# Low parts of kept products and divided queries in layer 0: from VectorE to GpSimd

### What does this kernel compute?

```python
xn = _layernorm(x)                       # x: 1 x 2048 x 256
# linear attention, 16 heads of 16
qp = elu(q) + 1;  kp = elu(k) + 1
attn = (qp @ (kp^T v)) / (qp . sum(kp) + 1e-6)
a = attn @ o_w.T + o_b
# feed-forward with 2:4 sparsity, inner width 1024
h = silu(xn @ w_gate) * (xn @ w_up)
h = h kept where |h| is among the two largest of its group of 4, else 0
x = x + a + h @ w_down
# layer 1: layernorm, attention with 16 heads of 128, mixture of 16 experts
```

### What does the change do?

`kept_lo` (8 calls of four 128x512 subtractions) and `divided_lo` (4 calls of one 128x1024 subtraction) leave VectorE's list and stand in GpSimd's, between the low part of the query weights and those of the key weights. Their operands, their results and the semaphores that they wait for and raise stay the same but for two waits ahead of the first call. The call `dve.wait_ge(y_ps, 0)` was always met; GpSimd waits for `zr_lo` in its place. What is left on VectorE keeps its order.

```diff
--- before.py
+++ after.py
@@ -808,6 +808,18 @@
                     pool.wait_ge(wk_hi, k + 1)
                     nc.gpsimd.tensor_tensor(wkl[k % 2], wkr[k % 2], wkh[k % 2].bitcast(F32), ALU.subtract).then_inc(wk_lo, 1)
 
+                def kept_lo(g):
+                    if g == 0:
+                        pool.wait_ge(mo_ps, 1)
+                        pool.wait_ge(zr_lo, 1)
+                    for k in range(4):
+                        pool.wait_ge(hs_hi, g * 4 + k + 1)
+                        nc.gpsimd.tensor_tensor(hsl[:, k, :], hh[g % 2][:, k, :], hsh[:, k, :].bitcast(F32), ALU.subtract).then_inc(hs_lo, 1)
+
+                def divided_lo(n):
+                    pool.wait_ge(at_hi, n + 1)
+                    nc.gpsimd.tensor_tensor(qpr[:, :, cols(n)], qp[:, :, cols(n)], ath[:].bitcast(F32), ALU.subtract).then_inc(at_lo, 1)
+
                 weights_lo(2)
                 weights_lo(3)
                 weights_lo(4)
@@ -822,7 +834,14 @@
                     output_bias(n)
                 pool.wait_ge(wq_hi, 1)
                 nc.gpsimd.tensor_tensor(wq[1], wqst, wq[0].bitcast(F32), ALU.subtract).then_inc(wq_lo, 1)
+                kept_lo(0)
+                divided_lo(0)
+                for n in range(1, NCH):
+                    kept_lo(2 * n - 1)
+                    kept_lo(2 * n)
+                    divided_lo(n)
                 key_weights_lo(0)
+                kept_lo(2 * L + 1)
                 pool.wait_ge(wk_lo, 2)
                 key_weights_lo(2)
                 key_weights_lo(3)
@@ -914,22 +933,10 @@
                         h = hh[g % 2][:, k, :]
                         nc.vector.scalar_tensor_tensor(h, cnt[:, k, :], lim, h, cmp, ALU.mult).then_inc(hm_rdy, 1)
 
-                def kept_lo(g):
-                    if g == 0:
-                        dve.wait_ge(mo_ps, 1)
-                        dve.wait_ge(y_ps, 0)
-                    for k in range(4):
-                        dve.wait_ge(hs_hi, g * 4 + k + 1)
-                        nc.vector.tensor_tensor(hsl[:, k, :], hh[g % 2][:, k, :], hsh[:, k, :].bitcast(F32), ALU.subtract).then_inc(hs_lo, 1)
-
                 def divide(n):
                     dve.wait_ge(zb_ps, n + 1)
                     a, b = qp[:, :, cols(n)], pair("spread", n)
                     nc.vector.tensor_tensor(a, a, ps[:, b:b + KT, :], ALU.mult).then_inc(at_rdy, 1)
-
-                def divided_lo(n):
-                    dve.wait_ge(at_hi, n + 1)
-                    nc.vector.tensor_tensor(qpr[:, :, cols(n)], qp[:, :, cols(n)], ath[:].bitcast(F32), ALU.subtract).then_inc(at_lo, 1)
 
                 def second_sums(n):
                     dve.wait_ge(y_ps, n * SG + SG)
@@ -1032,13 +1039,11 @@
                 dve.wait_ge(mo_hi, 1)
                 nc.vector.tensor_tensor(mol.rearrange("p k o -> p (k o)"), ps[:, 0, :], moh.rearrange("p k o -> p (k o)").bitcast(F32),
                                         ALU.subtract).then_inc(mo_lo, 1)
-                kept_lo(0)
                 member(0, 6)
                 member(0, 7)
                 compare(1)
                 count(1)
                 divide(0)
-                divided_lo(0)
                 for n in range(1, NCH):
                     g = 2 * n - 1
                     if n >= 2:
@@ -1050,7 +1055,6 @@
                     member(n, 1)
                     if n >= 2:
                         query_lo(n - 2)
-                    kept_lo(g)
                     divide(n)
                     member(n, 2)
                     member(n, 3)
@@ -1059,17 +1063,14 @@
                     keep(2 * n)
                     second_sums(n - 1)
                     member(n, 4)
-                    kept_lo(2 * n)
                     second_scale(n - 1)
                     member(n, 5)
-                    divided_lo(n)
                     member(n, 6)
                     member(n, 7)
                 g = 2 * NCH - 1
                 compare(g)
                 count(g)
                 keep(g)
-                kept_lo(g)
                 turned_lo(L - 1)
                 dve.wait_ge(wk_hi, 2)
                 dve.wait_ge(wk_lo, 1)
```

### What did one profiled run look like?

The page is one execution under the profiler, slowest core; times in us unless marked ns, Lnnn a source line. Parts: engine busy times, 40 slices in busy tenths (PEclk is TensorE's granted clock), DMA queues, the critical chain, the costliest instruction groups (busy, mean ns, idle before and its releaser), DMA issues.

```text
span 607.7 us, 9551 instructions; the slowest of 8 cores (595.5 to 607.7 us)
## 1 busy us (share of the span) xinstructions
PE 574.9 (95%) x3686; PEld 520.5 (86%) x3686; DVE 345.8 (57%) x716; ACT 292.4 (48%) x553; POOL 121.5 (20%) x67
## 2 busy tenths in 40 slices
PE   3999898999999899688999999999999999999998
PEld 3888687798798788687799999998989999999997
DVE  5944158868748759767644444555544444433464
ACT  2766233326326425547435544444444444576572
POOL 0165900000000000111921100000000000099881
PEclk9988687888778989979999999999999999999999
DMA  8322000000001000101501100000000001167871
GB/s 185 137 86 70 5 1 0 1 2 4 1 0 40 2 0 23 52 5 36 129 0 36 36 1 2 2 1 0 1 1 12 26 1 53 53 172 184 248 189 33
DMA packets 13902, 27.78 MB, mean 46 GB/s; under 512 B 2449, under 2 KB 7074, under 8 KB 13858
## 3 DMA queue, kind: packets, MB, share of 16 engines
q1 hardware_dynamic: 13858, 27.18, 16.1%
HBM read 26.63 MB, written 0.28 MB: 44 GB/s over the span
## 4 chain that ended last, share of the span: by engine, by line
PE 42%; POOL 4%; DMA 3%; DVE 1%; ACT 1%; issue 0%; SPq 0%; DVEq 0%; ACTq 0%; POOLq 0%
PE ps L1368 16%; PE ps L1338 15%; PE ps L1356 5%; DMA cst<-ctab 3%; PE ps L1450 2%; POOL w0l L1655 2%; PE ps L1460 2%; POOL acc_r L1655 1%; PE ps L1376 1%; DMA estg<-in_wo 1%; PE ps L1414 1%; ACT w0h L1553 0%; DVE mx L1662 0%; PE ps L1342 0%; SPq L1290 0%
## 5 line engine op out<-in xcount | busy, mean ns | idle before, releaser
L1662 DVE TENSOR_REDUCE mx<-ps 128x1 f32<-128x1024 f32 (+7 forms) x48 | 42.5, 910 | 104.4 <-PE ps L1338 100.3
L1368 PE MATMUL ps<-room_r,w0h 128*128 128x256 f32 x272 | 78.2, 288 | 0.0
L1368 PE MATMUL ps<-room_r,w0l 128*128 128x256 f32 x272 | 76.9, 283 | 0.0
L1368 PE MATMUL ps<-acc_r,w0h 128*128 128x256 f32 x272 | 76.9, 283 | 0.0
L1655 POOL TENSOR_TENSOR w0l<-estg,w0h 128x1024 fp32r<-128x1024 f32 (+1 forms) x14 | 29.7, 2133 | 223.8 <-ACT w0h L1553 223.8
L1526 ACT ACTIVATE w0h<-ps 128x512 fp32r<-128x512 f32 x68 | 37.3, 596 | 60.9 <-PE ps L1356 60.8
L407 PE MATMUL ps<-w0h,room_r 128*128 128x256 f32 x256 | 53.6, 307 | 9.1 <-DVE room_r L923 9.1
L1519 ACT ACTIVATE qp_f<-ps,nb 128x1024 f32<-128x1024 f32 (+7 forms) x48 | 41.1, 862 | 41.8 <-DVE nb L1672 33.7
L387 PE MATMUL ps<-xTh,w0h 128*128 128x512 f32 x128 | 56.9, 445 | 3.7 <-DVE w0l L955 2.6
L387 PE MATMUL ps<-xTl,w0h 128*128 128x512 f32 x128 | 55.8, 436 | 0.0
L387 PE MATMUL ps<-xTh,w0l 128*128 128x512 f32 x128 | 55.5, 434 | 0.0
(11 more groups left out here) (283 smaller groups left out, 1515.7 us busy)
## 6 DMA issues: line engine op xcount, KB each, us to landing
qp_f<-in_wexp SPq DMA_DIRECT2D x16, 384.0 KB, 5.5
estg<-in_wexp SPq DMA_DIRECT2D x9, 384.0 KB, 4.2
room_f<-in_w SPq DMA_DIRECT2D x6, 512.0 KB, 3.5
estg<-in_wv SPq DMA_DIRECT2D x4, 512.0 KB, 8.4
estg<-in_wo SPq DMA_DIRECT2D x4, 512.0 KB, 3.9
acc_f<-in_x SPq DMA_DIRECT2D x3, 512.0 KB, 10.9
room_f<-in_w SPq DMA_DIRECT2D x4, 256.0 KB, 6.4
ksum_f<-in_wk SPq DMA_DIRECT2D x2, 512.0 KB, 4.7
```

The costliest lines, as they stand in the source:

```text
L1368: e = nc.tensor.matmul(ps[:, 6 + u % 2, 0:D], pt[a][:, t, :], xn[b][:, t - at, :], start=t == at and k == 0, stop=t == at + j and k == 2)
L1662: nc.vector.tensor_reduce(mx[:, i % 2, x:x + 1], flat(a, b), AX.X, ALU.max).then_inc(mx_rdy, 1)
```

### What were the times without the change?

| | |
|---|---|
| median time | 611.77 us |
| profiled execution, slowest core, span | 607.7 us |
| TensorE busy | 574.9 us (95%) |
| VectorE busy | 345.8 us (57%) |
| ScalarE busy | 292.4 us (48%) |
| GpSimd busy | 121.5 us (20%) |

### What was expected?

TensorE was taken to set the time in the down products' stage. Terms 1.4 + 2.5 - 2.1 gave about +1.8 us, small waits and contention about cancelling, cut to +1.0 by the clock: 612.8 us, range 610.0 to 616.0.

### Faster or slower?

The edit hardly moved the run time (+0.35%).

The kernel went from a median of 610.95 us to 614.03 us (22 executions of each); the ratio is 1.0035, 95% interval 1.0023 to 1.0047. That is slower by 0.35%, +2.1 us by the ratio, with an interval of +1.4 to +2.9 us. The medians are over all executions, those in which one die ran at a lower clock are left out of every ratio here, and where such an execution was the profiled one, rows are taken from a core whose granted clock was not lowered (0.933 to 0.937 in the mean).

What follows compares the result with a forecast made beforehand.

Steps and rivals of the forecast that it cites:

- That only two places count: Down products: low parts end a TensorE wait only before the first and last down group; elsewhere they only fill slack.
- The first place: Before the first down group: GpSimd's four low parts, one slowed, end at 101.7 against 100.3, +1.4 us.
- The last place: Before the last down group: GpSimd's four low parts, one slowed, end at 262.2 against 259.7, +2.5 us.
- The earlier chain: Ahead of the last down group: ScalarE's waits for nb (1.28 us) and a weight load (0.86 us) go, -2.1 us.
- Small waits: TensorE's smaller waits: VectorE without about 27 us of work gives perhaps -0.5 us; contention takes about as much back.
- The clock that would hide part of it: Behind a longer TensorE wait: a better clock hides part of the loss, taking about +1.8 us to +1.0 us.
- the case called likeliest: Whole kernel: time within 0.5% of before, chance 0.62.

### Why the time came out slightly slower, and where the prediction held and missed

**The main cause.** The change slows the kernel by 0.35% (+2.1 us, interval 1.4 to 2.9) because in two places of layer 0 TensorE stands still until a group of four kept low parts is there, and at both GpSimd delivers later than VectorE did. TensorE's wait before the first down group rose from 2.69 to 3.92 us, before the last from 6.40 to 7.66 us. With these two groups put back on VectorE, and the other ten moved calls left on GpSimd, the waits were 2.69 and 4.16 us and the kernel was faster than the one before (ratio 0.9952, 0.9936 to 0.9967). With only these two groups moved it was 0.73% slower. The rest of the move is a gain that the two groups outweigh.

The sum of TensorE's five waits in this stage puts the kernel and its variants in the order of their times. The fifth column takes the clock in as well: it is the time from the start of the first wait to the next product behind the last group for which TensorE waits (at 274.93 before, 277.16 after), against before. The change in time is the ratio's, times 610.8 us:

| on GpSimd | first wait, us | last wait, us | all five, against before | whole stretch, against before | change in time, us (95%) |
|---|---|---|---|---|---|
| nothing moved (before) | 2.69 | 6.40 | 0 | 0 | 0 |
| all 12 calls (the change) | 3.92 | 7.66 | +2.67 | +1.82 | +2.1 (1.4 to 2.9) |
| all but the first and last group | 2.69 | 4.16 | -2.04 | -2.40 | -2.9 (-3.9 to -2.0) |
| first and last group only | 3.90 | 9.23 | +4.27 | +4.28 | +4.5 (+3.4 to +5.6) |
| all but the last group | 3.92 | 4.14 | -0.85 | -0.39 | -0.2 (-2.1 to +1.6) |
| all 12, VectorE's key weight subtraction later | 3.92 | 6.57 | +1.55 | +1.31 | +1.3 (+0.5 to +2.1) |

Each row is one core of one execution. The whole stretch differs by up to 3.3 us between the cores of one execution, so the order and the signs are evidence, and agreement to some tenths of a us is not.

**That only two places count: right.** The prediction said that low parts end a wait of TensorE at the first and the last down group only and fill slack elsewhere. In the trace after, these are the only matmuls that wait for GpSimd in this stage, and moving the other ten calls alone lengthened neither wait.

**The first place, +1.4 us forecast: right within 0.2 us, measured +1.23.** The forecast was GpSimd's four parts (5.1 us) from the first high part on, one of them slowed by 0.9 us. GpSimd began right behind the first high part, as forecast, and one of the four parts was held up: it took 2.05 us, and the group 5.73 us.

**The last place, +2.5 us forecast for the group: too small, measured +3.5** (7.66 us of waiting with the group on GpSimd, 4.14 us with it alone back on VectorE). The mis-sized term is contention: the forecast let one part be slowed, and two were. The four took 6.92 us: two at 1.27, one at 2.14 us beside VectorE's `keep` products, one at 2.36 us beside VectorE's 1.21 us subtraction of key weights. In full: the group is 4.4 us longer than VectorE's 2.49 us, 2.6 us of it by four undisturbed parts (4 x 1.27 = 5.1) and 1.8 by the two hold-ups, and GpSimd starts 0.9 us sooner than VectorE could (255.56 against 256.49): 3.5 us. The forecast had 0.9 us for the hold-ups. With the key weight subtraction moved behind, the group took 5.82 us and the wait fell by 1.09 us.

**The earlier chain, -2.1 us forecast: right on the slowest core, measured -2.35 us in the timeline and -2.24 us in TensorE's last wait** with the first and the last group on VectorE. ScalarE's two waits, 1.28 us for nb and 0.86 us for the weight load, both went there. The size hangs on the core, though. The wait for nb was 1.27 or 1.28 us on all six cores before and is gone on all. The wait for the weight load was between nothing and 1.19 us before, and one core still had 0.36 us after the change; where there had been none, TensorE's last wait fell by 1.5 us (5.70 to about 4.15).

**Small waits, -0.5 us and as much back by contention: the gain is not shown, the loss is 0.4 us.** The forecast took the gain from about 27 us of work off VectorE; the moved calls were 24.9 us. The wait at the second query product of the loop fell from 2.56 to 2.34 us on the slowest cores, but other cores had 2.33 us before as well. The one for a gate bank rose from 0.27 to 0.67 us (0.26 or 0.27 to at least 0.65 on all cores of like clock), since VectorE's tiny `tensor_scalar` (128x4) ahead of that product took 0.68 us beside a GpSimd subtraction and 0.17 us before. Below is that stretch after the change, VectorE and then GpSimd:

```profile
238.25 0.68 DVE L865 TENSOR_SCALAR rstd<-mv 128x4 f32<-128x4 f32 x1
238.85 0.68 DVE L909 TENSOR_TENSOR room_f<-sg_f,ps 128x512 f32<-128x512 f32 x1
...
234.24 5.90 POOL L817 TENSOR_TENSOR room_r<-hh_f,room_r 128x512 fp32r<-128x512 f32 x4 [19.07 <-ACT room_r L631]
```

**The clock that would hide part of it, -0.8 us forecast: about 0.6 us came back, but not for the reason given as far as the runs show.** The prediction took its sum of +1.8 us down to +1.0 because longer waits might be followed by a better clock. Between the two places the granted clock is the same in the mean, 0.87 of full speed (2.4 GHz). Behind the last wait it is not. The rows, by windows (span, PE, PEld, DVE, ACT, POOL busy, granted clock, DMA share, GB/s), are for each kernel the stretch between the places, the first 5 us behind the last wait, and all the time from the end of that wait to TensorE's next one. The kernel before:

```profile
110.00:262.00 152.00, 141.86 (x766) 124.65 (x765) 113.92 (x202) 72.73 (x122) 2.39 (x1) 0.87 0.05 12
...
259.84:264.84 5.00, 5.00 (x23) 5.00 (x24) 4.58 (x7) 2.91 (x6) 1.95 (x1) 0.50 0.01 3
...
259.84:274.93 15.09, 13.93 (x84) 13.26 (x85) 9.56 (x22) 7.06 (x14) 2.38 (x1) 0.83 0.02 5
```

The kernel after:

```profile
110.00:262.00 152.00, 141.06 (x761) 123.35 (x760) 99.41 (x173) 73.19 (x122) 53.44 (x33) 0.87 0.05 12
...
262.63:267.63 5.00, 5.00 (x27) 5.00 (x28) 0.00 (x0) 0.00 (x0) 2.19 (x1) 0.60 0.01 3
...
262.63:277.16 14.53, 13.36 (x85) 12.70 (x85) 4.99 (x15) 4.16 (x8) 2.19 (x1) 0.86 0.04 8
```

Behind the last wait TensorE ran at 0.50 of full speed (its lower level, 1.2 GHz) for the first 5 us before the change and at 0.60 in the mean after it, and the same products took 14.53 us where they had taken 15.09. All eight cores after (14.12 to 14.60 us) were quicker here than the six cores before (15.09 to 15.48). A longer wait is not shown to be the reason: with only the first and the last group on GpSimd the last wait was 9.23 us, and the stretch behind it took 15.31 us and began at 0.50 again; with these two back on VectorE the wait was 4.16 us and the stretch took 14.79; with VectorE's key weight subtraction later it took 14.16 to 15.33 us on the eight cores of one execution. What sets it stays open, so that the term came near its forecast is in part luck.

**The sum.** On the slowest cores the terms measured are +1.2 for the first place, +3.5 for the last group, -2.2 for the earlier chain, +0.2 for the small waits and -0.6 behind the last wait: +2.1 us. That this is the ratio's figure to a tenth is chance, since the cores differ by more. The forecast of +1.0 us was half of that, and nearly all it lacked is the second hold-up of GpSimd in the last group. The median of 614.03 us lies in the range of 610.0 to 616.0, 1.2 us above the 612.8 forecast, which started from 611.77 where the median before is now 610.95; the case called likeliest, within 0.5%, is what happened.

### What carries over to other kernels?

Before work goes from a fast engine to an idle slower one, look call by call at who waits for the result. Calls that only fill slack can go, and relieving the fast engine may shorten the chain behind it (here 2.24 us); calls on which TensorE waits should stay (here 2 of 12 cost 4.5 us). Time GpSimd's part with what VectorE runs beside it at that moment, every instruction of it, not with GpSimd's duration alone.

### What did the runs show of the hardware?

In the places shown here, a VectorE instruction with two inputs in SBUF and a subtraction of GpSimd in SBUF didn't share: one waited for the other. GpSimd's 128x512 float32 subtraction took 1.27 us beside VectorE instructions with a PSUM input, 2.14 us when it came up during two-SBUF-input `keep` products, and 2.36 us beside a 1.21 us two-SBUF-input subtraction. Moving that last one away took 1.1 us off GpSimd's group with no change to GpSimd's code. VectorE's tiny `tensor_scalar` (128x4, one input, in SBUF) was held up as well, 0.68 against 0.17 us. The Trainium skill, "SBUF — State Buffer", section "SBUF: two separate sides", says that the port pair shared by the two engines is an exclusive lock for which VectorE contends when it has two SBUF inputs (or a 2-port mode), and that the other side blocks for the whole instruction. This case's traces agree: the hold-ups of 0.87 and 1.09 us end with VectorE's instructions.

GpSimd's first part came up at 255.56, while the third of four back-to-back `keep` products ran, and did not get in between the third and the fourth: it ended 1.13 us after the last. The rows, VectorE and then GpSimd:

```profile
255.28 0.68 DVE L934 SCALAR_TENSOR_TENSOR room_f<-room_f 128x512 f32<-128x512 bf16 x1
255.88 0.68 DVE L934 SCALAR_TENSOR_TENSOR room_f<-room_f 128x512 f32<-128x512 bf16 x1
...
255.56 2.14 POOL L817 TENSOR_TENSOR room_r<-room_f,room_r 128x512 fp32r<-128x512 f32 x1 [7.56 <-ACT room_r L631]
```

GpSimd holds VectorE up, too. Right after the first divided low part moved, four `keep` products took 4.26 us where four take 2.49 us elsewhere, because GpSimd was at work beside the first (1.36 us, ending behind GpSimd) and the last of them (1.77 us, the same). The kernel after, VectorE, then GpSimd:

```profile
115.38 4.26 DVE L934 SCALAR_TENSOR_TENSOR room_f<-room_f 128x512 f32<-128x512 bf16 x4
...
117.27 0.68 DVE L934 SCALAR_TENSOR_TENSOR room_f<-room_f 128x512 f32<-128x512 bf16 x1
...
117.87 1.77 DVE L934 SCALAR_TENSOR_TENSOR room_f<-room_f 128x512 f32<-128x512 bf16 x1
...
113.80 2.40 POOL L821 TENSOR_TENSOR qp_r<-qp_f,ath 128x1024 fp32r<-128x1024 f32 x1 [11.83 <-ACT ath L636]
117.55 5.73 POOL L817 TENSOR_TENSOR room_r<-room_f,room_r 128x512 fp32r<-128x512 f32 x4 [1.35 <-ACT room_r L631]
...
117.55 1.54 POOL L817 TENSOR_TENSOR room_r<-room_f,room_r 128x512 fp32r<-128x512 f32 x1 [1.35 <-ACT room_r L631]
```

Here GpSimd's part came up at 117.55, again 0.28 us into the third `keep` product, and this time it got in ahead of the fourth. So a run of back-to-back VectorE instructions kept GpSimd out as a whole in one place and not in the other; what decides is not shown. TensorE did not wait there, so these 1.8 us cost nothing. For the ratio of the engines, the Trainium skill, "GPSIMD Engine Reference", section "Performance versus the Vector engine", has a float32 `tensor_tensor` addition of 2048 elements measured as 1.96 times slower on GpSimd. This case agrees for the subtraction: 1.27 against 0.68 us for 512 elements a partition, 1.9 times, where nothing held GpSimd up.
